# Turn of groups in a two-layer graph kernel: where the last key projection lands, which engine forms the input remainders, and how the layer product waits

**Profiler page.** One profiled execution on the slowest core, in us unless ns is written; L12 is line 12 of the kernel. 1 busy time (PEld: TensorE's weight loads), 2 busy tenths in 40 slices (PEclk: granted clock), 3 DMA queues, 4 the chain that ended last, 5 costly groups with the idle time before them and its releaser, 6 DMA issues.

```text
span 1523.5 us, 29912 instructions
## 1 busy us (share of the span) xinstructions
PE 1438.3 (94%) x10144; PEld 1215.9 (80%) x10144; DVE 1092.1 (72%) x2384; ACT 759.9 (50%) x2407; POOL 284.4 (19%) x253
## 2 busy tenths in 40 slices
PE   7998999999999999999999999999999999999874
PEld 5776888888887888888788887888888788887663
DVE  5675767687776777767687676877777677685845
ACT  5572274462825537274462826537283562826421
POOL 2412021121111212121221111212121121211110
PEclk9999999999999999999999999999999999999887
DMA  5211100202012020100202011020100202010010
GB/s 195 62 35 63 56 22 29 90 28 89 0 43 74 28 89 28 69 21 28 89 28 89 24 47 46 28 89 28 69 21 28 89 28 89 28 52 18 28 63 21
DMA packets 27668, 78.07 MB, mean 51 GB/s; under 512 B 2800, under 2 KB 15088, under 8 KB 27632
## 3 DMA queue, kind: packets, MB, share of 16 engines
q1 hardware_dynamic: 27632, 77.61, 14.7%
HBM read 52.44 MB, written 25.17 MB: 51 GB/s over the span
## 4 chain that ended last, share of the span: by engine, by line
PE 78%; DVE 8%; issue 6%; POOL 5%; ACT 2%; DMA 1%; SPq 0%; POOLq 0%; ACTq 0%; DVEq 0%
PE bank_n L978 40%; PE bank_s L978 10%; PE bank_u L1130 9%; PE bank_n L1140 5%; PE bank_s L1045 5%; PE bank_o L1058 3%; PE bank_s L1038 2%; POOL hT_lo L631 2%; DVE xn L826 2%; DVE hT_hi L893 1%; POOL xn L608 1%; PE bank_o L1066 1%; POOL rs L615 1%; PE bank_s L1078 1%; ACT pr L738 1%
## 5 line engine op out<-in xcount | busy, mean ns | idle before, releaser
L681 ACT ACTIVATE pr<-pr,nmax 128x128 f32<-128x128 f32 x768 | 297.2, 391 | 75.5 <-DVE nmax L799 75.4
L978 PE MATMUL bank_n<-hT_hi,w_hi 128*128 128x512 f32 x576 | 243.4, 423 | 21.1 <-POOL hT_lo L631 19.5
L837 DVE TENSOR_TENSOR nT_lo<-bank_n,nT_hi 128x512 fp32r<-128x512 f32 x192 | 132.3, 690 | 165.4 <-ACT nT_hi L711 164.5
L978 PE MATMUL bank_n<-hT_hi,w_lo 128*128 128x512 f32 x576 | 233.7, 406 | 0.0
L978 PE MATMUL bank_n<-hT_lo,w_hi 128*128 128x512 f32 x576 | 233.4, 405 | 0.0
L711 ACT ACTIVATE nT_hi<-bank_n 128x512 fp32r<-128x512 f32 x192 | 114.2, 596 | 209.6 <-PE bank_n L978 208.4
L794 DVE SCALAR_TENSOR_TENSOR pr<-bank_s,bias 128x512 f32<-128x512 f32 x192 | 131.2, 684 | 53.9 <-PE bank_s L1038 23.6
L978 PEld LDWEIGHTS bank_n<-hT_hi,w_hi 128*128 128x128 f32 x576 | 112.2, 195 | 56.5 <-POOL hT_lo L631 22.6
L681 ACT ACTIVATION_READ_ACCUMULATOR pr<-pr,nmax 128x1 f32 x768 | 145.5, 189 | 0.0
L799 DVE TENSOR_REDUCE nmax<-pr 128x4 f32<-128x512 f32 x192 | 131.8, 686 | 6.6
L978 PE MATMUL bank_n<-w_hi,hT_hi 128*128 128x384 f32 x384 | 133.6, 348 | 1.2 <-DVE nT_lo L837 1.2
(11 more groups left out here) (126 smaller groups left out, 3087.0 us busy)
## 6 DMA issues: line engine op xcount, KB each, us to landing
xn<-xn_in SPq DMA_DIRECT2D x16, 768.0 KB, 4.4
out_dram<-xn SPq DMA_DIRECT2D x16, 768.0 KB, 5.2
pr<-out_dram SPq DMA_DIRECT2D x16, 768.0 KB, 4.2
out_dram<-cs SPq DMA_DIRECT2D x16, 768.0 KB, 4.4
cs<-xT_in SPq DMA_DIRECT2D x15, 768.0 KB, 4.3
adj<-adj_in SPq DMA_DIRECT2D x16, 256.0 KB, 3.9
adjT<-adjT_in SPq DMA_DIRECT2D x16, 256.0 KB, 2.9
hl<-wl_in SPq DMA_DIRECT2D x2, 576.0 KB, 4.5
```

Source lines behind the costliest of these rows:

```text
L681: last = eng.activation(pr[:, q % 3, b, :], pr[:, q % 3, b, :], ACT.Exp, bias=nmax[:, q % 3, b:b + 1], accum_out=rsum[:, c, b, j:j + 1])
L837: eng.tensor_tensor(nT_lo[:, m, side, :], n_banks[k % 2][:, :], nT_hi[:, m, side, :].bitcast(F32), ALU.subtract).then_inc(n_lo_ok, 1)
L978: last = eng.matmul(out, a(c), b(c), start=(c == 0 and n == 0), stop=(c == DC - 1 and n == 2))
```

**Timings so far.**

| | before |
|---|---|
| time, median of 3 | 1519.35 us (1519.04 to 1520.84) |
| profiled execution: time, span | 1525.24 us, 1523.5 us |
| granted TensorE clock, mean | 0.977 |
| PE busy (matmul) | 1438.3 us, 94% |
| DVE, ACT, POOL busy | 1092.1 us (72%), 759.9 us (50%), 284.4 us (19%) |
| chain that ended last | PE 78%, DVE 8%, issue 6%, POOL 5%, ACT 2% |

**Task.**

```python
# attention (HD = 32)
q, k, v = x@Wq+bq, x@Wk+bk, x@Wv+bv                  # split into 12 heads
scores = q k^T / sqrt(HD) + beta*adj;  scores = where(adj > 0, scores, -9e15)
x = layernorm(x + softmax(scores) v)
# two layers, h = x at first
for l in range(2):
    m_left, m_right, h_lin = h@W_left[l].T, h@W_right[l].T, h@W_lin[l].T + b_lin[l]
    u = (h m_left^T) * triu(adj) + (h m_right^T) * triu(adj, 1)^T      # each / sqrt(384)
    a = exp(u) * adj;  ctx = (a / (sum(a) + 1e-10)) @ h_lin
    h = relu(norm(ctx) * ln_a[l] + ln_b[l])
out = layernorm(x + h)
```

**Modification.**

1. The last key projection, `A(5)`, is written to `bank_n1` of the graph layers instead of `bank_s1`. So `K(0)` waits for five projections rather than six; `K(2)` and `N(1,1)` wait for the sixth.
2. Of the three remainders `hT_lo` of layer 1's input, GpSimd forms the first, DVE the second and third, each right behind its cast.
3. The first product of either layer waits for its input by thirds; `N(1,0)` waits for `h1_ok` for its bank.
4. All lists are reordered. In the middle turn on TensorE, `A(3)` moves from behind `D(2)` to between `C(0,3)` and `A(4)`, `C(1,3)` goes between `D(1)` and `D(2)`, and `B(1)` and `B(2)` come earlier; on DVE the bias of the next group (`A(5)`) moves from ahead of `C(0,1)` to behind `B(3)`, ahead of `W`. The diff shows the middle lists of TensorE, ScalarE and DVE; the opening and closing lists and that of GpSimd and the DMA queue are reordered in the same manner.

```diff
 def middle_tensor():
-        (0, ("K", 0)), (-1, ("N", 1, 0)), (-1, ("N", 1, 1)), (0, ("T", 0)), (-1, ("N", 1, 2)), (0, ("T", 1)),
-        (-1, ("N", 1, 3)), (0, ("T", 2)), (0, ("T", 3)), (-1, ("N", 1, 4)), (0, ("K", 1)), (0, ("V", 0)),
-        (-1, ("N", 1, 5)), (-1, ("H", 1, 0)), (0, ("T", 4)), (-1, ("U", 1, 0)), (0, ("T", 5)), (0, ("O", 0)),
-        (0, ("T", 6)), (0, ("T", 7)), (-1, ("H", 1, 1)), (0, ("K", 2)), (0, ("V", 1)), (-1, ("U", 1, 1)),
-        (0, ("T", 8)), (-1, ("H", 1, 2)), (0, ("O", 1)), (-1, ("H", 1, 3)), (0, ("T", 9)), (0, ("T", 10)),
-        (0, ("T", 11)), (-1, ("C", 1, 0)), (-1, ("C", 1, 1)), (0, ("V", 2)), (-1, ("C", 1, 2)), (-1, ("C", 1, 3)),
-        (0, ("O", 2)), (1, ("A", 0)), (1, ("A", 1)), (1, ("A", 2)), (0, ("D", 0)), (0, ("D", 1)), (0, ("D", 2)),
-        (1, ("A", 3)), (0, ("N", 0, 0)), (0, ("N", 0, 1)), (0, ("N", 0, 2)), (0, ("N", 0, 3)), (0, ("N", 0, 4)),
-        (0, ("N", 0, 5)), (1, ("B", 0)), (0, ("H", 0, 0)), (0, ("H", 0, 1)), (0, ("U", 0, 0)), (0, ("H", 0, 2)),
-        (0, ("H", 0, 3)), (0, ("U", 0, 1)), (0, ("C", 0, 0)), (0, ("C", 0, 1)), (1, ("B", 1)), (0, ("C", 0, 2)),
-        (0, ("C", 0, 3)), (1, ("B", 2)), (1, ("A", 4)), (1, ("B", 3)), (0, ("W", 0)), (0, ("W", 1)), (0, ("W", 2)),
-        (1, ("A", 5)),
+        (0, ("K", 0)), (-1, ("N", 1, 0)), (-1, ("N", 1, 1)), (0, ("T", 0)), (-1, ("N", 1, 2)), (-1, ("N", 1, 3)),
+        (0, ("T", 1)), (0, ("T", 2)), (0, ("T", 3)), (-1, ("N", 1, 4)), (0, ("K", 1)), (0, ("V", 0)),
+        (-1, ("N", 1, 5)), (0, ("O", 0)), (0, ("T", 4)), (-1, ("H", 1, 0)), (-1, ("U", 1, 0)), (0, ("T", 5)),
+        (0, ("T", 6)), (0, ("T", 7)), (-1, ("H", 1, 1)), (0, ("K", 2)), (0, ("V", 1)), (-1, ("H", 1, 2)),
+        (-1, ("U", 1, 1)), (0, ("T", 8)), (-1, ("H", 1, 3)), (0, ("T", 9)), (0, ("O", 1)), (-1, ("C", 1, 0)),
+        (0, ("T", 10)), (0, ("T", 11)), (-1, ("C", 1, 1)), (0, ("V", 2)), (-1, ("C", 1, 2)), (0, ("O", 2)),
+        (1, ("A", 0)), (1, ("A", 1)), (1, ("A", 2)), (0, ("D", 0)), (0, ("D", 1)), (-1, ("C", 1, 3)), (0, ("D", 2)),
+        (0, ("N", 0, 0)), (0, ("N", 0, 1)), (0, ("N", 0, 2)), (0, ("N", 0, 3)), (0, ("N", 0, 4)), (0, ("N", 0, 5)),
+        (1, ("B", 0)), (0, ("H", 0, 0)), (0, ("H", 0, 1)), (1, ("B", 1)), (0, ("H", 0, 2)), (0, ("U", 0, 0)),
+        (0, ("H", 0, 3)), (0, ("U", 0, 1)), (0, ("C", 0, 0)), (0, ("C", 0, 1)), (1, ("B", 2)), (0, ("C", 0, 2)),
+        (0, ("C", 0, 3)), (1, ("A", 3)), (1, ("A", 4)), (1, ("B", 3)), (0, ("W", 0)), (0, ("W", 1)), (0, ("W", 2)),
+        (1, ("A", 5)),
...
 def middle_scalar():
-        (0, ("Q", 0)), (-1, ("N", 1, 0)), (0, ("Q", 1)), (-1, ("N", 1, 1)), (0, ("Q", 2)), (-1, ("N", 1, 2)),
-        (0, ("Q", 3)), (0, ("T", 0)), (-1, ("N", 1, 3)), (0, ("T", 1)), (0, ("T", 2)), (0, ("T", 3)),
-        (-1, ("N", 1, 4)), (1, ("P", 0)), (0, ("O", 0)), (0, ("Q", 4)), (-1, ("N", 1, 5)), (0, ("Q", 5)),
-        (0, ("Q", 6)), (0, ("Q", 7)), (0, ("T", 4)), (0, ("T", 5)), (0, ("T", 6)), (0, ("T", 7)), (-1, ("E", 1, 0)),
-        (1, ("P", 1)), (1, ("P", 2)), (0, ("O", 1)), (0, ("Q", 8)), (0, ("Q", 9)), (0, ("Q", 10)), (0, ("Q", 11)),
-        (0, ("T", 8)), (0, ("T", 9)), (0, ("T", 10)), (0, ("T", 11)), (-1, ("C", 1, 0)), (-1, ("E", 1, 1)),
-        (-1, ("C", 1, 1)), (0, ("O", 2)), (1, ("A", 0)), (-1, ("C", 1, 2)), (-1, ("C", 1, 3)), (1, ("A", 1)),
-        (0, ("D", 0)), (0, ("D", 1)), (0, ("D", 2)), (0, ("N", 0, 0)), (0, ("N", 0, 1)), (0, ("N", 0, 2)),
-        (1, ("A", 2)), (0, ("N", 0, 3)), (0, ("N", 0, 4)), (0, ("N", 0, 5)), (1, ("A", 3)), (0, ("E", 0, 0)),
-        (0, ("E", 0, 1)), (0, ("C", 0, 0)), (0, ("C", 0, 1)), (0, ("C", 0, 2)), (0, ("C", 0, 3)), (0, ("W", 0)),
-        (0, ("W", 1)), (1, ("A", 4)), (0, ("W", 2)), (1, ("A", 5)),
+        (0, ("Q", 0)), (-1, ("N", 1, 0)), (0, ("Q", 1)), (-1, ("N", 1, 1)), (0, ("Q", 2)), (-1, ("N", 1, 2)),
+        (0, ("Q", 3)), (0, ("T", 0)), (-1, ("N", 1, 3)), (0, ("T", 1)), (0, ("T", 2)), (0, ("T", 3)), (1, ("P", 0)),
+        (-1, ("N", 1, 4)), (1, ("P", 1)), (1, ("P", 2)), (0, ("O", 0)), (0, ("Q", 4)), (-1, ("N", 1, 5)),
+        (0, ("Q", 5)), (0, ("Q", 6)), (0, ("Q", 7)), (0, ("T", 4)), (0, ("T", 5)), (0, ("T", 6)), (0, ("T", 7)),
+        (-1, ("E", 1, 0)), (0, ("O", 1)), (0, ("Q", 8)), (0, ("Q", 9)), (0, ("Q", 10)), (0, ("T", 8)),
+        (0, ("Q", 11)), (0, ("T", 9)), (0, ("T", 10)), (0, ("T", 11)), (-1, ("C", 1, 0)), (-1, ("E", 1, 1)),
+        (-1, ("C", 1, 1)), (0, ("O", 2)), (1, ("A", 0)), (-1, ("C", 1, 2)), (0, ("D", 0)), (0, ("D", 1)),
+        (-1, ("C", 1, 3)), (0, ("D", 2)), (0, ("N", 0, 0)), (0, ("N", 0, 1)), (0, ("N", 0, 2)), (0, ("N", 0, 3)),
+        (0, ("N", 0, 4)), (0, ("N", 0, 5)), (0, ("E", 0, 0)), (1, ("A", 1)), (0, ("C", 0, 0)), (0, ("C", 0, 1)),
+        (0, ("E", 0, 1)), (1, ("A", 2)), (0, ("C", 0, 2)), (0, ("C", 0, 3)), (1, ("A", 3)), (0, ("W", 0)),
+        (1, ("A", 4)), (0, ("W", 1)), (0, ("W", 2)), (1, ("A", 5)),
...
 def middle_vector():
-        (0, ("S", 0)), (0, ("S", 1)), (0, ("S", 2)), (-1, ("N", 1, 0)), (-1, ("N", 1, 1)), (0, ("S", 3)),
-        (-1, ("N", 1, 2)), (-1, ("N", 1, 3)), (-1, ("N", 1, 4)), (0, ("S", 4)), (0, ("S", 5)), (0, ("S", 6)),
-        (-1, ("N", 1, 5)), (0, ("S", 7)), (0, ("O", 0)), (-1, ("M", 1, 0)), (-1, ("H", 1, 0)), (0, ("S", 8)),
-        (0, ("S", 9)), (0, ("S", 10)), (-1, ("H", 1, 1)), (0, ("S", 11)), (-1, ("M", 1, 1)), (-1, ("E", 1, 0)),
-        (-1, ("H", 1, 2)), (-1, ("H", 1, 3)), (0, ("O", 1)), (-1, ("E", 1, 1)), (-1, ("C", 1, 0)), (0, ("O", 2)),
-        (-1, ("C", 1, 1)), (0, ("X", 0)), (-1, ("C", 1, 2)), (0, ("X", 1)), (-1, ("C", 1, 3)), (-1, ("F", 0)),
-        (0, ("D", 0)), (0, ("D", 1)), (0, ("D", 2)), (-1, ("F", 1)), (-1, ("F", 2)), (-1, ("F", 3)),
-        (0, ("N", 0, 0)), (-1, ("F", 4)), (0, ("N", 0, 1)), (0, ("N", 0, 2)), (-1, ("F", 5)), (0, ("N", 0, 3)),
-        (-1, ("F", 6)), (0, ("N", 0, 4)), (0, ("N", 0, 5)), (-1, ("F", 7)), (-1, ("F", 8)), (-1, ("F", 9)),
-        (-1, ("F", 10)), (0, ("H", 0, 0)), (0, ("H", 0, 1)), (1, ("B", 0)), (-1, ("F", 11)), (0, ("M", 0, 0)),
-        (0, ("H", 0, 2)), (0, ("E", 0, 0)), (0, ("H", 0, 3)), (0, ("M", 0, 1)), (0, ("E", 0, 1)), (0, ("C", 0, 0)),
-        (1, ("A", 5)), (1, ("B", 1)), (0, ("C", 0, 1)), (0, ("C", 0, 2)), (0, ("C", 0, 3)), (0, ("Y", 0)),
-        (0, ("Y", 1)), (0, ("Y", 2)), (0, ("Y", 3)), (0, ("Y", 4)), (0, ("Y", 5)), (0, ("W", 0)), (0, ("W", 1)),
-        (1, ("B", 2)), (1, ("B", 3)), (0, ("W", 2)),
+        (0, ("S", 0)), (0, ("S", 1)), (-1, ("N", 1, 0)), (0, ("S", 2)), (-1, ("N", 1, 1)), (0, ("S", 3)),
+        (-1, ("N", 1, 2)), (-1, ("N", 1, 3)), (0, ("S", 4)), (0, ("S", 5)), (-1, ("N", 1, 4)), (0, ("S", 6)),
+        (-1, ("N", 1, 5)), (0, ("S", 7)), (0, ("O", 0)), (-1, ("M", 1, 0)), (-1, ("H", 1, 0)), (0, ("S", 8)),
+        (0, ("S", 9)), (0, ("S", 10)), (-1, ("H", 1, 1)), (-1, ("E", 1, 0)), (-1, ("H", 1, 2)), (0, ("S", 11)),
+        (-1, ("H", 1, 3)), (-1, ("M", 1, 1)), (0, ("O", 1)), (-1, ("E", 1, 1)), (-1, ("C", 1, 0)), (0, ("O", 2)),
+        (0, ("X", 0)), (-1, ("C", 1, 1)), (0, ("X", 1)), (-1, ("C", 1, 2)), (0, ("D", 0)), (0, ("D", 1)),
+        (-1, ("C", 1, 3)), (0, ("D", 2)), (-1, ("F", 0)), (0, ("N", 0, 0)), (-1, ("F", 1)), (0, ("N", 0, 1)),
+        (-1, ("F", 2)), (0, ("N", 0, 2)), (-1, ("F", 3)), (0, ("N", 0, 3)), (-1, ("F", 4)), (-1, ("F", 5)),
+        (0, ("N", 0, 4)), (-1, ("F", 6)), (0, ("N", 0, 5)), (-1, ("F", 7)), (-1, ("F", 8)), (-1, ("F", 9)),
+        (0, ("H", 0, 0)), (-1, ("F", 10)), (1, ("B", 0)), (0, ("H", 0, 1)), (-1, ("F", 11)), (0, ("H", 0, 2)),
+        (0, ("M", 0, 0)), (0, ("H", 0, 3)), (0, ("E", 0, 0)), (0, ("M", 0, 1)), (0, ("E", 0, 1)), (1, ("B", 1)),
+        (0, ("C", 0, 0)), (0, ("C", 0, 1)), (1, ("B", 2)), (0, ("C", 0, 2)), (0, ("C", 0, 3)), (0, ("Y", 0)),
+        (0, ("Y", 1)), (0, ("Y", 2)), (0, ("Y", 3)), (0, ("Y", 4)), (0, ("Y", 5)), (1, ("B", 3)), (1, ("A", 5)),
+        (0, ("W", 0)), (0, ("W", 1)), (0, ("W", 2)),
...
@@ -412,7 +411,8 @@
         yT_mm = sem("yT_mm")
         h1_ok = sem("h1_ok")
         h1_hi_ok = sem("h1_hi_ok")
-        h1_lo_ok = sem("h1_lo_ok")
+        h1_lo0_ok = sem("h1_lo0_ok")
+        h1_lo12_ok = sem("h1_lo12_ok")
         fa_ok = sem("fa_ok")
         fb_ok = sem("fb_ok")
         res1_ok = sem("res1_ok")
@@ -506,7 +506,8 @@
                 eng.wait_ge(x1_kept, (h + 1) * 16)
                 alone(eng)
                 if isinstance(h, int) and h in (0, G - 1):
-                    eng.wait_ge(h1_lo_ok, (h + 1) * DC)
+                    eng.wait_ge(h1_lo0_ok, h + 1)
+                    eng.wait_ge(h1_lo12_ok, (h + 1) * 2)
                 else:
                     eng.wait_ge(pt_mm, (h + 2) * NQ)
                     alone(eng)
@@ -624,12 +625,11 @@
                                       base=0, pattern=[[0, GB], [-1, N]], channel_multiplier=1).then_inc(tri_ok, 1)
                     eng.affine_select(out=tri[:, :, 1, :], in_=adj[:, :, :], compare_op=ALU.is_gt, fill=0.0,
```

(61 more changed lines are left out.)

**Forecast.** The prediction took TensorE to bound the turn of groups. From 1519.35 us it took 10 us for 13 middle turns and 5 us for the first and last groups, giving 1504 us, range 1494 to 1517.

**After the run.** The edit saved 1.6% of the run time.

| | before | after |
|---|---|---|
| time, median | 1519.62 us (1519.04 to 1520.84) | 1496.7 us (1496.61 to 1497.45) |
| ratio, 95% interval | | 0.9841 (0.9829 to 0.9853) |
| profiled execution: time, span | 1525.24 us, 1523.5 us | 1496.61 us, 1494.9 us |
| granted TensorE clock, mean | 0.977 | 0.987 |

The change takes 22.9 us off the median. The profiled execution of before was 5.6 us above its own median, so the two traces differ by 28.6 us of span.

The account below looks back on a forecast made before the run.

Parts of the forecast that it names:

- the net gain of a middle turn: Middle turns of TensorE: two waits shrink, less a charge for lost cover; net 0.75 us a turn, 10 us over 13 turns.
- the ends: First and last group, without cover: thirds and DVE save some 2.4 us each at layer 1's first product, 5 us.
- the lost cover: Behind the transposes of x1 on TensorE: the covering projection is gone, charged at 0.2 us a turn.
- the last remainder: Layer 1's input in a middle turn: its last remainder was put near 745.5 instead of 745.69 us.
- The remainders on DVE: Layer 1's input: two remainders move from GpSimd (1.26 us each) to DVE (0.68 us for a subtraction of this size).
- the bank: Key product: last key projection leaves the score banks and `v` is written earlier, so its 1.07 us wait should go.
- The strongest other side: Middle turn: bias ahead of casts and missing x1 cover cost TensorE 1.5 us each, about 1530 us; slower given 0.10.

**Why the prediction was right, and where its sum was off.**

The forecast was 1504 us with a range of 1494 to 1517; the median is 1496.7, 22.9 us below before where 15 had been forecast. The direction and the net gain of a middle turn were right, one term was missing, and the ends were put too low.

- **The main cause.** TensorE bounds the kernel, and the change takes idle time out of it: in each middle turn the key product `K(0)` had waited 1.07 us for DVE's values and the first layer-1 product `N(1,0)` 0.87 us for GpSimd's last input remainder, and both waits are gone. In twelve middle turns of the traces TensorE idles 12.5 us instead of 24.1, and the undisturbed turn (one without a fall of the clock) shrinks from 90.28 to 89.46 us. Neither the new lists nor the new code rules do this alone. The rules (a layer bank for the last key projection, two remainders on DVE, waits by thirds) with the old lists took 1516.08 us, the new lists with the old rules 1541.34 us, both against 1521.92 us for before on that chip. On DVE the new lists put the values ahead of the layer inputs, which ends the key product's wait for them; but on TensorE they also take away the projection that covered the wait for the remainders of x1. Waiting by thirds makes that harmless: with full waits put back and nothing else, the changed kernel took 1540.27 us. The lists with waits by thirds and neither of the other two rules were not tried.
- **The net of a middle turn.** I said that the first layer-1 product would end 1.6 us earlier, that the third product, which waits for the remainder `nT_lo` of the first one's result and through it for the softmax chain on DVE, would let 0.7 to 1.0 us of that through, and that 0.75 us would be left after 0.2 for the lost cover. The undisturbed turn gained 0.82 us. The net was right, its terms were not. Counted from the transposes into layer 1's input (`W`), the last remainder ended 1.2 us earlier where I had put 0.2 (5.66 us behind them for 6.84), and the first product began 2.3 us earlier. TensorE's waits up to the third product fell from 1.95 to 0.55 us, so 1.4 us came through. A new wait at layer 0's first product took 0.27 back, and 0.3 more went half to matmul time (88.4 us a turn for 88.3) and half to pauses under 0.15 us each, neither of which I had priced. That these errors cancelled to within 0.1 us is luck.
- **The remainders on DVE and the bank.** I counted the two remainders moved from GpSimd to DVE as a help beside the thirds. Over the whole kernel they were none: with all three back on GpSimd it took 1495.51 us, a ratio to before of 0.9834 (0.9818 to 0.9851) against 0.9841 (0.9829 to 0.9853) for the change. On DVE they end earlier, but they delay the first head's bias pass by 0.7 us, and that pass is at the start of the chain that releases the third product. The bank of the last key projection was worth little: with it put back the kernel took 1499.77 us, a ratio of 0.9864 (0.9848 to 0.9881), and a wait of 0.86 us for that projection replaced the 0.55 us.
- **The strongest other side.** It said that the bias ahead of the casts and the missing cover behind the transposes of x1 might cost 1.5 us a turn each, for 1530 us. The two bias passes took 1.2 us, but they held the first cast back by only 0.2 (the relu ended at 730.16 us, the cast began at 730.40). The cover is another matter. The wait that it hid is 0.27 us only since the product waits by thirds; with the full wait it is 1.9 us. My 0.2 us for it was near, but I had not seen that it hung on the thirds.
- **The missing term: TensorE's clock.** I had read one turn, of 90.3 us, and left the mean granted clock of 0.977 unpriced. In five of twelve middle turns of before, the granted clock fell to 0.50 behind the two waits, which cost 1.3 us each time, 6.6 us in the profiled execution. After the change none of the twelve has a fall (1.00 in every 2 us). Nine useless matmuls a turn that filled those waits in the kernel before took the falls away and 4.6 us off the median (1517.36 against 1521.92, ratio 0.9968, 0.9955 to 0.998). So the waits cost twice, once as idle time and once as slow matmuls after them.
- **The ends.** I gave the first and the last group 2.4 us each, 5 in all, for layer 1's first product alone. Its wait for its input fell from 4.31 to 1.13 us in the first group and from 3.95 to 1.06 us in the last, 6.1 us in all. The thirds did nearly all of that: with full waits and two remainders on DVE these two are 4.01 and 3.13 us, with thirds and all three remainders on GpSimd 1.45 and 1.06. The opening and the two closing stages together gave 12.0 us of the traces (3.3, of which 1.0 is the thirteenth middle turn, 5.7 and 3.0). What I had not priced is the closing turn, 91.4 to 85.7 us. Its idle time fell from 13.6 to 10.4 us, and its matmuls, one more than before, were busy 75.3 us for 77.8, with the clock at 0.96 for 0.93. With the old lists and the new rules that turn took 88.6 us. Which move in the closing list earned the other 2.9 us was not tried.

The traces differ by 28.6 us and the medians by 22.9, because the profiled execution of before was itself 5.6 us above its median. How much of each term a typical execution shows is therefore known to a few microseconds only.

**What to carry to other kernels.**

Compare several turns of a loop before pricing one: if their lengths come in two sizes, read the granted clock in each, for here 2.0 us of waits cost 1.3 us more in slow matmuls behind them, in five turns of twelve. Let a product wait for its operands piece by piece before moving the work that forms them to another engine; here taking the first back cost some 42 us (ratio 1.0117 for 0.9841), taking the second back nothing. A new order and a new rule of waiting should be tried together, since each alone may show little or a loss.

**What the runs showed of the hardware.**

- In the kernel before, the granted clock fell to 0.50 in five of twelve turns, each time behind waits of 1.07 to 1.09 and 0.87 us with 1.2 us of matmuls between them, and the matmuls behind them took 0.63 instead of 0.40 us. With the old lists and the new rules it fell in seven of twelve turns behind a single wait of 1.8 us. But in the kernel with the new lists and old rules, with three waits of 0.9 to 1.9 us in each turn, it did not fall once in twelve turns (granted 1.00 in every 2 us of them). In the kernel before, the idle time was needed for the falls (with those two waits filled none of twelve turns has one, granted 1.00 in every 2 us), yet over these kernels its amount does not say in which turns they come. What does was not tried.
- A cast on DVE beside a subtraction on GpSimd took 1.41 us and ended 0.3 us after it (741.31 to 742.72, GpSimd 741.14 to 742.43 in the timeline of before); with GpSimd idle, from 740.63, it took 0.43 us. The next one in that turn took 0.78 us and ended at 744.35, GpSimd's subtraction at 744.07. After the change it took 1.03 us and ended at 732.47, GpSimd's subtraction at 732.20. So these three casts began 0.17, 0.77 and 0.54 us into GpSimd's subtraction and ended 0.29, 0.28 and 0.27 us behind it. That they waited for its end rather than running at a lower rate is my reading of these times. DVE's two additions for `v`, which read a matmul bank and began at 742.64, took 1.01 us beside GpSimd's subtraction of 742.80 to 744.07 and ended at 743.65, 0.42 us ahead of it; one of them with GpSimd idle took 0.55 us (from 733.21).
